# Choosing tokens and running the last experts: two stages made into one

## The chip, the cores and the metric

The kernel runs on one core of a Trainium2 chip. The metric is device time of one execution in microseconds. Its engines are TensorE (PE in the profile, PEld for its weight loads), VectorE (DVE), ScalarE (ACT), GpSimd (POOL) and SyncE (SP, which here only issues transfers). Each engine runs its own instructions in order and waits on semaphores that others raise.

## The reference

16 sequences of 512 tokens of 128 values (8,192 tokens) go through four blocks, each added to its input: a Mamba block, eight experts of which each token takes one, an attention block with 16 heads, and 48 experts that choose their tokens. The change lies in the last block:

```
logits = xf @ Wr.T                          # 8192 x 48
vals, idx = top_k(logits.T, 256)            # each expert takes its 256 best tokens
w = softmax(vals, axis=-1)                  # over the 256 tokens of one expert
xg = xf[idx]
h = gelu(einsum('ecd,esdm->ecsm', xg, W1) + b1)     # S = 4 segments of 128
y = einsum('ecsm,esmk->ecsk', h, W2) + b2           # 4 segments of 32 give 128
out = zeros.at[idx].add(y * w)
```

`xf` is the normalised output of the attention block. All of this is float32. A token can be taken by several experts, so the experts' results are added up.

## The kernel before

Four stages follow one another; each is a block of instructions for all engines, and a stage begins when all engines have left the one before. The first (`mamba_and_experts`) and most of the second (`attention`) are not touched.

In `attention` a loop over 16 sequences works on tiles of 128 tokens. Its end matters here: VectorE writes the attention's sum to `x_all`, SP stores that to `out`, VectorE normalises it to `xl`, TensorE makes the logits, and VectorE copies them twice (`logit_copy`, L1227 and L1229): behind the row in `xl`, which SP stores to a table `token_rows` in HBM (rows of 128 + 48 values), and to `plain`, from which ordered 16-bit numbers `upper` and `lower` and a running maximum `run_max` are made.

`choose_tokens` first finds each expert's cut, the number of its 256th best token, bit by bit: 32 rounds for two halves of the experts, in which VectorE compares (`mark`), TensorE counts and VectorE narrows. Then it makes the token lists for eight experts at a time (q = 0 to 5):

- `chain(q)`, VectorE: four comparisons (L1666 to L1669), two products written with a stride (L1671, L1673), two running sums (L1675).
- `rank(q)`, TensorE: adds up across partitions; `digits(q)`, VectorE: each taken token's slot, as two hexadecimal digits.
- `heat(q, half)`, VectorE: one-hot matrices of both digits (L1697), and one times the tile number (L1702); ACT scales the other by the partition number (L1562).
- `invert(q)`, TensorE: 64 products that turn "slot of token" into "token of slot"; `collect(q)` on VectorE (L1707 to L1711); `put(q)`, TensorE: 16 products; `tokens(q)`, VectorE: the list to `slot_token` (L1717).

All six lists are made before the stage ends. No work of the experts lies beside them.

`chosen_experts` then loops over the 48 experts. GpSimd gathers an expert's 256 rows with two indirect transfers (L1841), eight experts ahead, and adds its weighted results to `out` with two more (L1851); the add of expert e waits until all earlier adds have landed, and between two adds comes the gather of expert e + 8. SP loads the expert's weights and its second bias, spread over the partitions. TensorE turns the rows (L1897), makes the four segments of the way up (L1911), and the way down with eight products in which the hidden values are the weights and `w2`, padded with zeros to 128 columns per segment, is streamed (L1918). ACT copies the turned rows and applies the GELU (L1878). The shares (the softmax over an expert's tokens) are made for four experts at a time: VectorE subtracts the maximum (L1943), ACT takes the exponential (L1873), TensorE adds up (L1903), VectorE inverts and multiplies. VectorE adds the bias (L1962) and multiplies by the share (L1968); four buffers `yw` hold results until they are added.

Of the kernel before, what the change touches and what calls it, by code (L numbers as in the profile page):

```python
# [10 lines left out]
I32 = mybir.dt.int32  # L11
# [33 lines left out]
def constants(nc, ctx, prefix, specs, cst):  # L45
# [22 lines left out]
    ("b1", [P, NE1, SEG], F32, "e_b1"))  # L68
# [822 lines left out]
def attention(nc, c, w, loaded, x_all, keys, run_max, NB):  # L891
# [4 lines left out]
    with ExitStack() as ctx:  # L896
# [36 lines left out]
        xl = sb("xl", [P, TPB, ROW])  # L933
        xl_t = sb("xl_t", [P, SEQ])
        plain = sb("plain", [P, TPB, NE1])
# [53 lines left out]
        row_done = sem("row_done")  # L989
# [15 lines left out]
        def _(sp):  # L1005
            for dst, src in c["last"][0]:
                sp.dma_start(dst, src).then_inc(c["last"][1], 16)
            with sp.Fori(0, NB) as i:

                sp.wait_ge(x3_done, i + 1)  # L1010
                sp.dma_start(out_t[:, bass.ds(i * TPB, TPB), :],
                             x_all[:, bass.ds(i * TPB, TPB), :]).then_inc(x3_stored, 16)
                sp.wait_ge(row_done, i + 1)
                sp.dma_start(rows_t[:, bass.ds(i * TPB, TPB), :], xl[:, :, :]).then_inc(row_stored, 16)
# [114 lines left out]
        def _(dve):  # L1129
# [94 lines left out]
            def logit_copy(i):  # L1224
                dve.wait_ge(logits_made, i + 1)
                lg = m_ps[:, 0:TPB * NE1].rearrange("p (t e) -> p t e", e=NE1)
                dve.tensor_copy(xl[:, :, P:ROW], lg).then_inc(row_done, 1)  # L1227
                dve.wait_ge(run_maxed, i) if not isinstance(i, int) or i else None
                dve.tensor_scalar(plain[:, :, :], lg, 0.0, None, ALU.add).then_inc(row_copied, 1)  # L1229

            def key(i, k):
# [3 lines left out]
                if k == 0:  # L1235
                    dve.wait_ge(row_copied, i + 1)
                    dve.sem_inc(go, 1)
                    dve.tensor_scalar(number[:, :, :], plain[:, :, :].bitcast(I32), 31, 2 ** 31 - 1,
                                      ALU.arith_shift_right, ALU.bitwise_and).then_inc(numbered, 1)
                    dve.wait_ge(numbered, 2 * i + 1)  # L1240
                    dve.tensor_tensor(number[:, :, :], number[:, :, :], plain[:, :, :].bitcast(I32),
# [6 lines left out]
                if k == 2:  # L1248
                    dve.tensor_reduce(high[:, :], plain[:, :, :].rearrange("p t e -> p e t"), AX.X,
# [228 lines left out]
def choose_tokens(nc, w, loaded, keys, run_max, slot_token, max_all):  # L1478
# [4 lines left out]

    NG = 2
    GE = NE1 // NG
    NPLACE = NE1 // 8
    TILES_AT_ONCE = 4
    with ExitStack() as ctx:
# [9 lines left out]
        ident, ones, ones_b, before, fresh, code, part, tile_no, e_mask, place, _ = (  # L1498
            w[spec[0]] for spec in CHOICE_CONSTANTS)
        upper, lower = keys  # L1500

        second = sb("second", [P, NG, NTILE, GE], U16)
        marks = sb("marks", [P, NG, NTILE, GE], BF16)
        above = sb("above", [P, NG, NTILE, GE], U16)
# [3 lines left out]
        bit = sb("bit", [P, NG, GE])  # L1508

# [11 lines left out]
        coded = sb("coded", [P, NTILE, 2, 128], BF16)  # L1521
        token = sb("token", [P, 16, 8])
        spread = sb("spread", [P, 16, 2, 8])
        top = sb("top", [NE1, 1])
        top_diag = sb("top_diag", [NE1, NE1])

        n_ps = pb("n_ps", [P, NG, SEQ])
        r_ps = pb("r_ps", [P, 2, 8, NTILE])
        o_ps = pb("o_ps", [P, SEQ])
        i_ps = pb("i_ps", [P, SEQ])  # L1530
        m_ps = pb("m_ps", [P, SEQ])
# [4 lines left out]
        cut = sem("cut")  # L1536
        topped = sem("topped")
        top_t = sem("top_t")
        filled = sem("filled")
# [8 lines left out]
        placed = sem("placed")  # L1548
        block = ctx.enter_context(nc.Block())

        HT = NTILE // 2

        @block.scalar
        def _(act):
            act.wait_ge(loaded, 16 * len(CHOICE_CONSTANTS))
            act.activation(tile_full[:, :, :], tile_no[:, :].unsqueeze(2).to_broadcast([P, NTILE, P]),
                           ACT.Copy).then_inc(filled, 1)
            for q in range(NPLACE):
                for hf in range(2):
                    act.wait_ge(hots, 2 * q + hf + 1)  # L1560
                    tl = slice(hf * HT, (hf + 1) * HT)
                    act.activation(coded[:, tl, 0, :], hot_b[:, tl, :, :].rearrange("p t a e -> p t (a e)"), ACT.Copy,  # L1562
                                   scale=part[:, 0:1]).then_inc(coded_s, 1)

        @block.tensor
        def _(pe):
            pe.wait_ge(loaded, 16 * len(CHOICE_CONSTANTS))

# [9 lines left out]
            def rank(q):  # L1578
# [3 lines left out]
                for k in range(2):  # L1582
                    out = r_ps[:, k, :, :].rearrange("p e t -> p (e t)")
# [502 lines left out]
```

## Time and profile before

| | |
|---|---|
| median of 3 runs | 3974.84 us (3974.39 to 3976.37) |
| profiled execution | 3972.35 us, of which the span is 3970.5 us |
| busy in the span | PE 85%, PEld 61%, DVE 69%, ACT 56%, POOL 69% |
| mean granted clock of TensorE | 0.94 |

The span runs from the first instruction to the last. [...] "x2" in a timeline counts records; a float32 product leaves two. In a row, what stands in brackets or behind the bar is the idle time of the engine just before, and what ended it. Busy shares are means over stages that have different limits, so they say little by themselves; the stages are to be looked at one by one.

### The profile page before, as it was taken

The page shows a single profiled execution, that of the slowest core. Times are in us where ns is not written, and L with a number is a line of the kernel's source. Part 1 is how long each engine was busy: PE and PEld are TensorE (multiplying, and loading weights), DVE is VectorE, ACT ScalarE, POOL GpSimd, SP SyncE. Part 2 cuts the span into 40 slices and gives each one's busy share as a digit, 9 for nine tenths or more (in the row PEclk, how much of TensorE's full clock was granted, in tenths as well). Part 3 has the DMA queues.
Part 4 walks back from the last instruction along what each step waited for, and adds up shares of the span by engine and source line. Part 5 has one row for each costly group of instructions (what it writes and reads, how often), then busy time and mean ns, then how long its engine had stood idle before and what let it go on. Part 6 is the DMA issues. An engine that isn't in the chain of part 4 may idle for free. (4 is left out here: it accounts for less than half of the span.)

```text
span 3970.5 us, 71873 instructions
## 1 busy us (share of the span) xinstructions
PE 3356.7 (85%) x25625; PEld 2408.7 (61%) x25625; DVE 2750.2 (69%) x4212; ACT 2226.2 (56%) x4232; POOL 2733.0 (69%) x1789
## 2 busy tenths in 40 slices
PE   3877878877877999999999999999999996466764
PEld 1333434433434777777777777777777775355664
DVE  4888888888884766676666766676666766995111
ACT  5778878878873555555555555555555552023442
POOL 3776776776762877887788877887787872003776
PEclk8899999999997999999999999999999998867887
DMA  3000000000000000000000000000000000002553
GB/s 120 32 23 32 32 21 32 32 21 33 31 22 16 1 8 8 4 5 8 8 4 5 8 8 8 4 5 8 8 4 5 8 8 7 1 1 63 112 104 64
DMA packets 92407, 91.61 MB, mean 23 GB/s; under 512 B 34688, under 2 KB 73216, under 8 KB 92032
## 3 DMA queue, kind: packets, MB, share of 16 engines
q1 hardware_dynamic: 73728, 72.94, 6.1%
q0 software_dynamic: 18432, 14.95, 2.6%
q8 instruction: 206, 3.38, 0.3%
q14 instruction: 41, 0.34, 0.0%
HBM read 71.35 MB, written 16.52 MB: 22 GB/s over the span
## 5 line engine op out<-in xcount | busy, mean ns | idle before, releaser
L1042 POOL TENSOR_SCALAR b_probs<-b_probs,b_inv 128x512 f32<-128x512 f32 x1024 | 1586.1, 1568 | 393.3 <-DVE b_inv L1199 391.6
L1078 ACT ACTIVATE b_probs<-b_s_ps,b_neg_max 128x512 f32<-128x512 f32 x1024 | 695.2, 693 | 680.1 <-DVE b_neg_max L1194 680.1
L340 POOL TENSOR_TENSOR choice_place<-a_h,a_c_row 128x1024 f32<-128x1024 f32 x256 | 546.2, 2139 | 255.2 <-DVE a_h L683 246.7
L1194 DVE TENSOR_REDUCE b_neg_max<-b_s_ps 128x2 f32<-128x1024 f32 x512 | 601.9, 1217 | 93.1 <-PE b_s_ps L1354 93.1
L683 DVE TENSOR_TENSOR_SCAN a_h<-key_home,a_drive 128x1024 f32<-128x1024 f32 x256 | 585.5, 2287 | 33.8 <-ACT key_home L482 0.9
L779 PE MATMUL a_y_ps<-choice_place,a_ident_f 128*128 128x512 f32 x1024 | 531.7, 644 | 56.3 <-POOL choice_place L340 43.2
L1366 PE MATMUL b_pt_ps<-attention_ident,b_probs 128*128 128x128 f32 x4096 | 559.0, 279 | 8.6 <-POOL b_probs L1042 8.4
L1354 PE MATMUL b_s_ps<-b_k_t,b_q_t 64*128 64x256 f32 x4096 | 512.8, 390 | 20.1 <-issue 18.1
L1366 PEld LDWEIGHTS b_pt_ps<-attention_ident,b_probs 128*128 128x128 f32 x4096 | 438.4, 141 | 139.5 <-issue 112.7
L1378 PEld LDWEIGHTS b_o_ps<-b_probs_t,b_v 128*64 128x64 f32 x8192 | 443.5, 137 | 115.0 <-ACT b_probs_t L1085 72.8
L1378 PE MATMUL b_o_ps<-b_probs_t,b_v 128*64 128x128 f32 x8192 | 505.3, 276 | 0.0
L1354 PEld LDWEIGHTS b_s_ps<-b_k_t,b_q_t 64*128 64x128 f32 x4096 | 375.7, 187 | 168.3 <-issue 116.0
L1204 DVE COPY b_probs_t<-b_pt_ps 128x512 f32<-128x512 f32 x512 | 350.8, 685 | 166.2 <-PE b_pt_ps L1366 162.2
L1085 ACT ACTIVATE b_probs_t<-b_pt_ps 128x512 f32<-128x512 f32 x512 | 304.1, 594 | 281.7 <-PE b_pt_ps L1366 278.2
L779 PEld LDWEIGHTS a_y_ps<-choice_place,a_ident_f 128*128 128x128 f32 x1024 | 192.1, 200 | 245.6 <-issue 149.6
L678 DVE TENSOR_TENSOR a_drive<-a_du,a_b_ps 128x1024 f32<-128x1024 f32 x256 | 313.4, 1224 | 26.8 <-POOL a_du L328 4.4
L1841 POOL DMA_INDIRECT d_xg<-token_rows,slot_token x96 | 95.3, 993 | 335.7 <-issue 335.1
L1199 DVE RECIPROCAL b_inv<-b_sums 128x2 f32<-128x2 f32 x512 | 87.0, 172 | 224.1 <-ACT b_probs L1078 224.1
L772 PE MATMUL a_b_ps<-a_proj,a_pick_b 128*128 128x512 bf16 x256 | 102.9, 402 | 139.7 <-DVE a_drive L678 139.4
L1078 ACT ACTIVATION_READ_ACCUMULATOR b_probs<-b_s_ps,b_neg_max 128x1 f32 x1024 | 214.8, 210 | 0.1
L481 ACT ACTIVATE key_home<-a_delta,a_a_neg 128x512 f32<-128x512 bf16 x256 | 183.4, 716 | 29.6 <-DVE a_h L683 23.3
L1918 PE MATMUL d_y_ps<-d_w,d_hid 128*128 128x128 f32 x768 | 131.6, 300 | 75.9 <-ACT d_hid L1878 75.9
(234 smaller groups left out, 4934.9 us busy)
## 6 DMA issues: line engine op xcount, KB each, us to landing
a_c_row<-a_c_rows SPq DMA_DIRECT2D x64, 512.0 KB, 3.8
d_w<-in_e_w SPq DMA_DIRECT2D x48, 256.0 KB, 2.7
token_rows<-b_xl SPq DMA_DIRECT2D x16, 352.0 KB, 3.3
out<-x_all SPq DMA_DIRECT2D x16, 256.0 KB, 2.3
d_w<-in_e_w SPq DMA_DIRECT2D x48, 64.0 KB, 3.0
d_b<-in_e_b SPq DMA_DIRECT2D x48, 64.0 KB, 3.9
d_xg<-token_rows,slot_token POOLq DMA_INDIRECT x96, 2.6
out<-d_yw,slot_token POOLq DMA_INDIRECT x96
```

Source lines behind the costliest of these rows:

```text
L340: pool.tensor_tensor(hc[:, n % 2, :, :], h[:, n % 4, :, :], c_row[:, n, :].unsqueeze(1).to_broadcast([P, 2, SEQ]), ALU.mult).then_inc(hc_m ...
L678: dve.tensor_tensor(drive[:, :, :], du[:, par, :, :], b_ps[:, :].unsqueeze(1).to_broadcast([P, 2, SEQ]), ALU.mult).then_inc(drove, 1)
L683: dve.tensor_tensor_scan(h[:, n % 4, :, :].rearrange("p a b -> p (a b)"), decay[:, n % 4, :, :].rearrange("p a b -> p (a b)"), drive[:, :, ...
L779: ins = pe.matmul(y_ps[:, k, :], ident_f[:, :], hc[:, n % 2, k, :], start=n == 0, stop=n == NST - 1)
L1042: pool.tensor_scalar(probs[:, g % 4, h, :], probs[:, g % 4, h, :], inv[:, g % 4, h:h + 1], None, ALU.mult).then_inc(evened, 1)
L1078: ins = act.activation(probs[:, g % 4, h, :], s_ps[:, g % 2, h, :], ACT.Exp, bias=neg_max[:, g % 2, h:h + 1], accum_out=sums[:, g % 2, h:h ...
L1085: act.activation(probs_t[:, g % 4, 0, :, :], pt_ps[:, 0, :, :], ACT.Copy).then_inc(turn_out_act, 1)
L1194: dve.tensor_reduce(neg_max[:, g % 2, :], s_ps[:, g % 2, :, :], AX.X, ALU.max, negate=True).then_inc(maxed, 1)
L1204: dve.tensor_copy(probs_t[:, g % 4, 1, :, :], pt_ps[:, 1, :, :]).then_inc(turn_out_dve, 1)
L1354: ins = pe.matmul(s_ps[:, g % 2, h, cols], q_t[own_rows, j % 2, t * P:(t + 1) * P], k_t[own_rows, j % 2, cols], start=half == 0, stop=half ...
L1366: ins = pe.transpose(pt_ps[:, h, kt, :], probs[:, g % 4, h, kt * P:(kt + 1) * P], ident[:, :])
L1378: ins = pe.matmul(o_ps[h * DH:(h + 1) * DH, t * P:(t + 1) * P], v[:, j % 2, kt, h * DH:(h + 1) * DH], probs_t[:, g % 4, h, kt, :], start=k ...
```

## The change

`choose_tokens` and `chosen_experts` become one stage.

- The search is as before. In its first rounds the experts' maxima are spread to all partitions; GpSimd subtracts them from all logits (kept now in the place of `x_all`, once that is stored), ACT takes the exponential, and SP writes the result to the 48 last values of each row of the table. So a gathered row brings its exponentials along; the sum over an expert's tokens is two products of TensorE with one column.
- Only list 0 is made ahead of the first gather. List 1 is made in pieces during experts 0 to 4; list q of the others from expert 8q - 16 on, in twelve steps (`steps`). The products of `chain` read with a stride and write without; its comparisons are now `test`.
- Gathers go four experts ahead, not eight. A buffer of gathered rows is free when its expert's result is weighed.
- The way down has `w2` as the weights (32 columns for each segment, placed at columns 0, 32, 64 and 96) and the hidden values streamed, so the result has the outputs on the partitions. ACT adds the second bias (a constant, no longer loaded per expert), TensorE turns the result back, and VectorE multiplies by exponential and inverse sum.

```diff
 # logit_copy, VectorE, attention
-                dve.tensor_copy(xl[:, :, P:ROW], lg).then_inc(row_done, 1)
-                dve.wait_ge(run_maxed, i) if not isinstance(i, int) or i else None
-                dve.tensor_scalar(plain[:, :, :], lg, 0.0, None, ALU.add).then_inc(row_copied, 1)
+                dve.wait_ge(x3_stored, i * 16 + 16)
+                dve.tensor_scalar(plain(i), lg, 0.0, None, ALU.add).then_inc(row_copied, 1)
...
+        def steps(e):
+            return [(q, e - (8 * q - 16)) for q in range(2, NPLACE) if 0 <= e - (8 * q - 16) < 12]
...
 # SyncE
+                wait(sp, downed, e - RW + 1)
+                sp.dma_start(w1[:, k, :, :], cst["e_w1"][e, :, :, :]).then_inc(w_in[k], 16)
+                sp.dma_start(w2[:, k, :, :], cst["e_w2"][e, :, :, :]).then_inc(w_in[k], 16)
+            sp.wait_ge(raised, 1)
+            sp.dma_start(rows.rearrange("(t p) d -> p t d", p=P)[:, :, P:ROW], logits).then_inc(rows_done, 16)
...
 # GpSimd
+            def gather(e):
+                if e % 8 == 0:
+                    pool.wait_ge(slotted, e // 8 + 1)
+                wait(pool, weighed, e - RX + 1)
...
+            pool.wait_ge(top_out, 1)
+            pool.tensor_tensor(logits, logits, top_row[:, :].unsqueeze(1).to_broadcast([P, NTILE, NE1]),
+                               ALU.subtract).then_inc(lowered, 1)
+            pool.wait_ge(rows_done, 16)
+            for e in range(LEAD):
+                gather(e)
+            for e in range(NE1):
+                add(e)
+                if e + LEAD < NE1:
+                    gather(e + LEAD)
...
 # ScalarE
+            def y_out(e):
+                act.wait_ge(downed, e + 1)
+                wait(act, turned, e - 1)
+                act.activation(y[:, e % 2, :], y_ps[:, 0:2 * P], ACT.Identity, bias=b2[:, e:e + 1]).then_inc(y_read, 1)
...
+            for e in range(NE1):
+                for s in range(SEG):
+                    gelu(e, s)
+                    if s == 1 and e:
+                        y_out(e - 1)
+                    if s == 2 and e + 1 < NE1:
+                        turn_out(e + 1)
+                code_part(1, 0) if e == 0 else None
+                code_part(1, 1) if e == 2 else None
+                for q, k in steps(e):
+                    code_part(q, 0) if k == 6 else None
+                    code_part(q, 1) if k == 8 else None
...
 # TensorE
+            def down(e):
+                pe.wait_ge(gelued, SEG * e + SEG)
+                wait(pe, y_read, e)
+                for s in range(SEG):
+                    ins = pe.matmul(y_ps[s * SEG_OUT:(s + 1) * SEG_OUT, 0:2 * P], w2[:, e % RW, s, :],
+                                    hid[:, e % 2, s, :], start=True, stop=True, tile_position=(0, s * SEG_OUT))
+                ins.then_inc(downed, 1)
+            def turn_back(e):
+                pe.wait_ge(y_read, e + 1)
+                wait(pe, weighed, e)
+                for h in range(2):
+                    pe.matmul(back_ps[:, 2 * P:2 * P + 1], ones[:, :], xg[:, e % RX, h, P + e:P + e + 1],
+                              start=h == 0, stop=h == 1)
+                for h in range(2):
+                    ins = pe.transpose(back_ps[:, h * P:(h + 1) * P], y[:, e % 2, h * P:(h + 1) * P], ident[:, :])
+                ins.then_inc(turned, 1)
...
+            put(0)
+            rank(1)
+            turn(0)
+            for e in range(NE1):
+                up(e, 0)
+                up(e, 1)
+                down(e - 1) if e else None
+                turn(e + 1) if e + 1 < NE1 else None
+                up(e, 2)
+                turn_back(e - 1) if e else None
+                up(e, 3)
+                invert(1, 0) if e == 1 else None
+                invert(1, 1) if e == 3 else None
+                put(1) if e == 4 else None
+                for q, k in steps(e):
+                    rank(q) if k == 3 else None
+                    invert(q, 0) if k == 7 else None
+                    invert(q, 1) if k == 9 else None
+                    put(q) if k == 11 else None
...
 # VectorE
+                dve.tensor_tensor(kept[:, 1, :, :], by_expert[3], by_expert[0], ALU.mult)
+                own(dve.tensor_tensor(kept[:, 0, :, :], by_expert[2], by_expert[1], ALU.add))
...
+            def result(e):
+                dve.wait_ge(turned, e + 1)
+                dve.reciprocal(inv[:, e % 2:e % 2 + 1], back_ps[:, 2 * P:2 * P + 1]).then_inc(shared, 1)
+                dve.wait_ge(shared, e + 1)
+                wait(dve, added, 32 * (e - 3))
+                for h in range(2):
+                    ins = dve.tensor_scalar(yw[:, e % 4, h, :], back_ps[:, h * P:(h + 1) * P],
+                                            xg[:, e % RX, h, P + e:P + e + 1], inv[:, e % 2:e % 2 + 1],
+                                            ALU.mult, ALU.mult)
+                ins.then_inc(weighed, 1)
...
+            for e in range(NE1):
+                result(e)
+                heat(1, 1) if e == 0 else None
+                heat(1, 2) if e == 1 else None
+                collect(1) if e == 3 else None
+                tokens(1) if e == 4 else None
+                for q, k in steps(e):
+                    test(q) if k == 0 else None
+                    chain(q) if k == 1 else None
+                    digits(q) if k == 3 else None
+                    heat(q, k - 4) if 4 <= k <= 6 else None
+                    collect(q) if k == 9 else None
+                    tokens(q) if k == 11 else None
```

## Rows read from the trace of the kernel before

**Rows 1.** Stages: length; busy of PE, PEld, DVE, ACT, POOL; clock; DMA share; GB/s.

```profile
3330.00:3442.00 112.00, 61.20 (x1027) 51.24 (x1026) 104.41 (x268) 6.88 (x1) 0.00 (x0) 0.89 0.01 1
3442.00:3628.00 186.00, 106.28 (x606) 85.95 (x606) 163.75 (x154) 44.50 (x12) 0.00 (x0) 0.68 0.00 0
3650.00:3920.00 270.00, 190.52 (x1161) 174.02 (x1159) 48.30 (x213) 125.51 (x250) 210.25 (x162) 0.85 0.59 111
```

**Rows 2.** Chain that ended last, 3650 us to the end, by line and one piece.

```profile
by line: DMA out<-d_yw,slot_token 27.9%; issue 25.4%; POOL out L1851 21.4%; POOL d_xg L1841 6.7%; PE d_y_ps L1918 4.7%; PE d_h_ps L1911 4.1%; DVE d_yw L1968 2.6%; DMA d_xg<-token_rows,slot_token 2.5%; PE d_t_ps L1897 0.4%; ACT d_hid L1878 0
...
3799.24 4.85 DMA out<-d_yw,slot_token
```

**Rows 3.** Timeline of GpSimd among the experts: start us, us, engine, line, operation [idle].

```profile
3628.05 1.23 POOL L1841 DMA_INDIRECT d_xg<-token_rows,slot_token  x1 [306.76 <-issue]
...
3650.23 1.62 POOL L1851 DMA_INDIRECT out<-d_yw,slot_token  x1 [2.15 <-DVE d_yw L1968]
...
3731.16 1.62 POOL L1851 DMA_INDIRECT out<-d_yw,slot_token  x1 [0.30 <-issue]
...
3737.57 1.63 POOL L1851 DMA_INDIRECT out<-d_yw,slot_token  x1 [0.30 <-issue]
...
3917.44 1.62 POOL L1851 DMA_INDIRECT out<-d_yw,slot_token  x1 [0.30 <-issue]
...
3958.59 1.55 POOL L1851 DMA_INDIRECT out<-d_yw,slot_token  x1 [2.46 <-DMA out<-d_yw,slot_token]
```

**Rows 4.** Timeline of VectorE, and one row of TensorE: list making.

```profile
3326.28 0.36 DVE L1227 COPY b_xl<-b_m_ps 128x192 f32<-128x192 f32 x1 [3.83 <-PE b_m_ps L1400]
...
3442.39 0.42 DVE L1666 TENSOR_TENSOR c_tests<-key_home,c_cut_u 128x512 bf16<-128x512 int16 x1
...
3443.86 2.44 DVE L1671 TENSOR_TENSOR c_kept<-c_tests 128x512 bf16<-128x512 bf16 x1
...
3445.91 0.63 DVE L1672 TENSOR_TENSOR c_tests<-c_tests 128x512 bf16<-128x512 bf16 x1
...
3453.80 1.22 DVE L1683 SCALAR_TENSOR_TENSOR c_order<-c_r_ps,c_kept 128x1024 f32<-128x1024 f32 x1 [2.41 <-PE c_r_ps L1589]
...
3472.96 3.67 PE L1599 MATMUL c_o_ps<-c_coded,c_hot_a 128*128 128x256 bf16 x32 [1.37 <-ACT c_coded L1562]
...
3620.16 0.29 DVE L1707 COPY c_token<-c_o_ps 128x128 f32<-128x128 f32 x1 [5.04 <-PE c_o_ps L1599]
...
3626.39 0.17 DVE L1717 CAST slot_token<-c_i_ps 128x16 uint32<-128x16 f32 x1 [5.15 <-PE c_i_ps L1608]
```

**Rows 5.** Single lines: least, median and greatest ns, first and last start.

```profile
L340 POOL TENSOR_TENSOR choice_place<-a_h,a_c_row x256: 2119/2130/3112, 58.6 to 1220.7; 128x1024 f32<-128x1024 f32 x128
...
L683 DVE TENSOR_TENSOR_SCAN a_h<-key_home,a_drive x256: 2285/2287/2289, 56.3 to 1218.3; 128x1024 f32<-128x1024 f32 x128
...
L1968 DVE TENSOR_SCALAR d_yw<-d_y,d_wgt x96: 278/285/612, 3649.5 to 3940.5; 128x128 f32<-128x128 f32 x96
```

**Rows 6.** Timeline of TensorE: attention, first expert, steady experts, after two pauses.

```profile
3290.57 1.97 PE L1378 MATMUL b_o_ps<-b_probs_t,b_v 128*64 128x128 f32 x32
...
3633.09 0.69 PE L1897 MATMUL d_t_ps<-choice_ident,d_xg 128*128 128x128 f32 x2 [6.74 <-DMA d_xg<-token_rows,slot_token]
...
3652.54 0.38 PE L1897 MATMUL d_t_ps<-choice_ident,d_xg 128*128 128x128 f32 x2
3652.76 0.60 PE L1911 MATMUL d_h_ps<-d_xg_t,d_w 128*128 128x256 f32 x2
3653.19 0.61 PE L1918 MATMUL d_y_ps<-d_w,d_hid 128*128 128x128 f32 x4
...
3699.50 0.44 PE L1897 MATMUL d_t_ps<-choice_ident,d_xg 128*128 128x128 f32 x2 [2.40 <-DMA d_xg<-token_rows,slot_token]
...
3708.29 1.22 PE L1918 MATMUL d_y_ps<-d_w,d_hid 128*128 128x128 f32 x4 [7.92 <-ACT d_hid L1878]
```

**Rows 7.** Group of a line on VectorE, list making: busy us, mean ns.

```profile
L1697 DVE TENSOR_TENSOR c_hot_a<-c_slot_a,choice_code 128x4096 bf16<-128x4096 bf16 x12 | 27.5, 2288 | 0.2
```

More of the change, by code:

```diff
@@ L1475, in _, with chosen_experts @@
             logits(NB - 1)
-def choose_tokens(nc, w, loaded, keys, run_max, slot_token, max_all):
+def chosen_experts(nc, c, cst, w, loaded, keys, logits, run_max):
+    rows, out = c["rows"], c["out"]
     NG = 2
@@ L1548, in choose_tokens @@
         placed = sem("placed")
-        block = ctx.enter_context(nc.Block())
-        HT = NTILE // 2
+        w_in = [sem(f"w_in{k}") for k in range(RW)]
+        gathered = [sem(f"gathered{k}") for k in range(RX)]
+        flipped = sem("flipped")
+        flip_out = sem("flip_out")
+        upped = sem("upped")
+        gelued = sem("gelued")
+        downed = sem("downed")
+        y_read = sem("y_read")
+        turned = sem("turned")
+        shared = sem("shared")
+        weighed = sem("weighed")
@@ new lines, in chosen_experts, with wait, rows_here, half @@
+        added = sem("added")
+        block = ctx.enter_context(nc.Block())
+        def wait(engine, semaphore, count):
+            if count > 0:
+                engine.wait_ge(semaphore, count)
+        def rows_here(engine, e):
+            engine.wait_ge(gathered[e % RX], 32 * (e // RX + 1))
+        def steps(e):
+            return [(q, e - (8 * q - 16)) for q in range(2, NPLACE) if 0 <= e - (8 * q - 16) < 12]
+        def half(hf):
+            return slice(hf * HT, (hf + 1) * HT)
+        @block.sync
@@ L1553, in _, with code_part, turn_out @@
         @block.scalar
         def _(act):
+            def code_part(q, hf):
+                act.wait_ge(hots, 2 * q + hf + 1)
+                act.activation(coded[:, half(hf), 0, :], hot_b[:, half(hf), :, :].rearrange("p t a e -> p t (a e)"),
+                               ACT.Copy, scale=part[:, 0:1]).then_inc(coded_s, 1)
+            def turn_out(e):
+                act.wait_ge(flipped, e + 1)
+                wait(act, upped, SEG * (e - 1))
+                act.activation(xg_t[:, e % 2, :], t_ps[:, 0:2 * P], ACT.Copy).then_inc(flip_out, 1)
@@ L1555, in _ @@
             act.wait_ge(loaded, 16 * len(CHOICE_CONSTANTS))
+            act.wait_ge(lowered, 1)
+            act.activation(logits, logits, ACT.Exp).then_inc(raised, 1)
             act.activation(tile_full[:, :, :], tile_no[:, :].unsqueeze(2).to_broadcast([P, NTILE, P]),
                            ACT.Copy).then_inc(filled, 1)
[L1558 to L1563, printed above, removed]
+            code_part(0, 0)
@@ new lines, in _ @@
+            for k in range(3):
+                heat(0, k)
+            chain(1)
+            collect(0)
+            tokens(0)
+            digits(1)
+            heat(1, 0)
+            for e in range(NE1):
+                result(e)
+                heat(1, 1) if e == 0 else None
[9 more added lines that the diff above has]
+                    tokens(q) if k == 11 else None
```

423 lines of the change are left out of this document (146 added, 277 removed).

## The prediction

> **What bounds the kernel now.** I read the stages first, then the chain that ended last, then GpSimd's own timeline. The stages after the attention, which is not touched except for one copy, are three [rows 1]. The search for each expert's cut (3330 to 3442 us) is VectorE's: 104.41 of 112 us busy, GpSimd at nothing. The making of the token lists (3442 to 3628) is VectorE's again, 163.75 of 186 us, with GpSimd still at nothing. The experts (from 3628) are GpSimd's: 210.25 of 270 us in instructions, with 0.30 us of issue between every two; TensorE is busy 190.52 us at a granted clock of 0.85. The chain through the experts says the same: scatter transfers, issue time and GpSimd's own scatters and gathers hold over 80% of it [rows 2].
>
> GpSimd's rows give the period [rows 3]. The first gather starts at 3628.05, the first scatter ("add") at 3650.23, 22.2 us later. When nothing is late, an add follows the last after 6.41 us (3731.16 to 3737.57: two adds, two gathers, four gaps, no slack). Over the 40 periods from 3650.23 to 3917.44 the mean is 6.68 us: some adds land late, as the one issued at 3799.24, 4.85 us to landing [rows 2]. The last eight adds have no gather beside them and run at (3958.59 - 3917.44) / 7 = 5.88 us; each waits for the landing of the one before. From 3917.44 to the end of the span are 53.1 us.
>
> So the reader is to see a stage in which GpSimd has nothing to do, followed by one in which it alone sets the pace.
>
> **The change part by part.** The first list still has to be made ahead of the first gather, the other five are cut into pieces between the results. I follow the path.
>
> Attention: one copy per sequence leaves VectorE, and only the last lies on the path: 0.36 us [rows 4]. The copy that stays now also waits for the store of the same tiles; behind it stand the keys, and TensorE's next projections wait for it. VectorE already waits there, 3.83 us in the last sequence, for logits that come after the normalising and the transposes, so the store has that cover and I cost it at nothing; without it each of 16 sequences would pay up to a landing, which for the slow add was 4.85 us. The list making began at 3442.4, so at 3442.0 now.
>
> Inside the search GpSimd subtracts 3,072 values per partition. Its nearest row is 2.13 us for 1,024 [rows 5], so 6.4 us, beside 112 us. If it shut VectorE out for all that time, 6.4 us would be added; but VectorE's scan with two inputs keeps 2285 to 2289 ns next to those subtract-like instructions, so I take 0. The exponential is one ACT instruction in the same cover. The table's 8,192 pieces of 192 bytes are then written: in the 22.2 us before the first add 2,048 larger rows were gathered, at which pace it would take at most 89 us of the cover. At the single-gather pace (256 rows in 5.04 us, [rows 3, 6]) it would be 161 us and the first gather 25 us late; I take 0, because those 5.04 us are mostly one transfer's latency.
>
> First list. Before, the second half of the inversion ended at 3472.96 + 3.67 = 3476.6 [rows 4]. Two products with a strided result, 2.44 us each, are turned so that the result is contiguous; the nearest row, contiguous throughout, is 0.63 us. Bounds 0.42 and 2.44; I take 0.63, so 3.6 us saved together. The four comparisons for the second list go into the 2.41 us in which VectorE waits for the ranks: nothing. So the inversion ends at 3472.7. From there to the list the last group's rows give 3620.16 to 3626.56, 6.4 us: 3479.1. The first gather follows 0.3 us later with no stage boundary between: 3479.4, against 3628.05. This is the gain: 149 us, less what follows.
>
> First add. Four experts are gathered ahead, not eight, and no shares of four experts need to be ready. Rows land 5.0 us after the first gather [rows 6]; then come a turn at the low clock (0.69), two ways up, four GELUs, 3.71 us of ACT's coding for list 1 (44.5 us over 12, [rows 1]) in front of expert 1's GELUs, the way down, the bias, the turn back and the result. I estimate 20 us; bounds 14 (no coding in front) and 22.2 as before. First add at 3499.4.
>
> The period. GpSimd issues what it did. 44 adds have a gather behind them instead of 40, since it runs four ahead. The question is whether others keep up.
>
> TensorE, at the high clock [rows 6]: a way up 0.43 us, a turn 0.22. The way down becomes four products with 32 columns of weights and 256 streamed. The trace has no such tile; the nearest is the attention's 64-column one, where 16 products of 128 columns take 1.97 us against 16 x 0.22 = 3.5 one after another, so two run at a time. Bounds 0.44 (four at a time) and 1.76 (one); I take 0.88. The turn back adds 0.22 and two products of one column, about 0.32 each by the 16 placing products in 5.15 us [rows 4]. Sum 1.72 + 0.88 + 0.22 + 0.22 + 0.64 = 3.7 us per expert. The lists add 106.28 / 6 = 17.7 us per eight experts, 2.2 each, at a mean clock of 0.68. Together 5.9, under 6.41. The clock has reason to stay high: a pause of 2.40 us did not lower it (the next turn 0.44 against 0.38), one of 7.92 did (1.22 against 0.61 for the way down). That long pause came while ACT stood before the exponential of four experts' shares; this step is gone from the stage.
>
> VectorE: 163.75 / 6 = 27.3 us per eight experts, 3.4 each, plus a result (two instructions of 0.285 [rows 5] and a reciprocal), about 1.1: 4.5. Its largest piece is two of 2.29 us [rows 7]; with a result 5.7 us, still inside a period. ACT has the coding, 2 x 3.71 per eight, against a copy, four GELUs and a bias: well inside.
>
> The lead of four: rows of expert e+4 land 3.8 + 5.0 = 8.8 us after add e starts. TensorE waits for the rows of e+6 (two periods later) before it turns e+4 back, so add e+4 can start at 2 periods + 8.8 + 1.5 (turn, up, turn back) + 1.0 (result and hand-over) = 2 periods + 11.3 after add e. It is wanted after 4. This holds for any period above 5.7 us. A list's last piece stands behind result 8q-5, one expert ahead of the gather that needs it.
>
> So the period lies between 6.41 and 6.68. The loads are spread (before, TensorE's bursts released four experts' weights together), 320 KB per expert rather than 384, which speaks for the lower end; list pieces speak for the higher. I take 6.55.
>
> Sum: 3499.4 + 44 x 6.55 = 3787.6; from the first add without gather the old 53.1 less four periods of 5.88: 29.5; span 3817.1. The profiled run took 1.85 us more than its span, so 3818.9, and the median of the runs stands 2.5 above the profiled run: 3821 us, 3.9% under 3974.84.
>
> **Rivals.** *Late adds or a shared port* (3867). VectorE's list pieces now run beside GpSimd's descriptors. For: one of the old results took 612 ns instead of 285 beside them. Against: GpSimd's own two-input instruction kept 2119 to 2130 ns beside VectorE's scan. If every one of the six 2.29 us pieces held a GpSimd instruction for half its length and the shorter ones for a little, 8 us per list, the period would be 7.6 (6.55 + 8/8): 44 x 1.05 = 46 us more; landings of 4.85 us in every other period would do the same. [...]
>
> [...]
>
> *The lists are not hidden* (3961). If each of five lists came late by VectorE's whole 28 us, the gain would go back but for 12 us. Against: the expert of slack above.
>
> *Slower* (4048): the four 32-column products run one after another and the clock stays low. 2 x (1.72 + 1.76 + 0.22 + 0.22 + 0.64) = 9.1, plus 2.2 to 3.0 for the lists, 11.7 us: 44 x 5.15 = 227 more. The change loses from a period of (3970.5 - 29.5 - 3499.4) / 44 = 10.04 us on. For: nothing in the trace shows a 32-column tile. Against: the 64-column pairs.
>
> **How the numbers follow.** Forecast 0.62, late adds or port 0.23, low clock 0.08, lists not hidden 0.02, slower 0.05. The range is 3806 (period 6.41 and a first add 5 us sooner, with some clearance) to 3872 (the first rival, with a little of the 6.4 us for the subtraction); it leaves out the other three and a remainder. About 0.2% is what a measurement of this kernel can tell from no change: faster 0.94, same 0.01, slower 0.05.
>
> **What would show it.** Right: the first gather near 3479; the first add near 3499; adds 6.4 to 6.7 us apart; a span near 3817; granted clock over 0.85 among the experts; no long VectorE wait between list pieces. The port: GpSimd's gathers above 1.0 and adds above 1.67 us while VectorE heats. The low clock: ways up at 0.85 us from start to start. Wrong altogether: adds 10 us apart, or a gap ahead of every eighth gather.

## Result and profile after

The changed kernel takes 3882.8 us (median of 4 runs, 3879.4 to 3885.8) against 3975.6 in the same comparison: a ratio of 0.9766 with a 95% interval of 0.9749 to 0.9783. It is faster, by 93 us and not by the forecast 154; the time lies above the range.

The path was the forecast one, and so was the engine that sets the end. The span is 3877.6 us where the prediction had 3817.1, 60.5 more, and the difference stands at two places: the first gather came 9.1 us late, and the 44 periods behind the first add were 7.78 us long and not 6.55, 54.1 us together. The first add came 17.3 us after the first gather (2.7 sooner than forecast), the tail was as forecast.

Stages of the changed kernel, with the columns of [rows 1]: the search, the experts while lists are made, the experts after the last list.

```profile
3330.00:3446.00 116.00, 58.16 (x995) 48.60 (x995) 108.45 (x262) 9.68 (x2) 6.67 (x1) 0.91 0.12 26
3506.00:3775.00 269.00, 206.51 (x1256) 145.75 (x1261) 134.27 (x202) 115.91 (x206) 214.14 (x132) 0.81 0.41 78
3775.00:3848.00 73.00, 57.70 (x305) 37.86 (x308) 11.57 (x39) 29.96 (x68) 57.48 (x46) 0.79 0.50 97
```

GpSimd is busy 214 of 269 us while lists are made, about what it was before [rows 1], but in that time it gets through fewer experts. Its timeline, which answers to [rows 3], tells why. L1627 is a gather, L1637 an add; the second number is the length.

```profile
3488.49 1.23 POOL L1627 DMA_INDIRECT c_xg<-token_rows,c_slot_token  x1 [141.87 <-DVE c_slot_token L1916]
...
3505.82 3.42 POOL L1637 DMA_INDIRECT out<-c_yw,c_slot_token  x1 [4.42 <-DVE c_yw L1925]
...
3565.02 2.98 POOL L1627 DMA_INDIRECT c_xg<-token_rows,c_slot_token  x1 [0.30 <-issue]
...
3815.85 1.62 POOL L1637 DMA_INDIRECT out<-c_yw,c_slot_token  x1 [0.30 <-issue]
...
3822.27 1.62 POOL L1637 DMA_INDIRECT out<-c_yw,c_slot_token  x1 [0.30 <-issue]
...
3847.95 1.63 POOL L1637 DMA_INDIRECT out<-c_yw,c_slot_token  x1 [0.30 <-issue]
```

Without a list the period is 6.42 us (3815.85 to 3822.27; before it was 6.41), the add 1.62. Beside a list an add took 3.42 and a gather 2.98. VectorE's timeline in the same two places (L1881 makes a one-hot matrix, L1901 multiplies one by the tile number; these are the long pieces of a list):

```profile
3505.46 2.28 DVE L1901 TENSOR_TENSOR c_coded<-c_hot_b,c_tile_full 128x4096 bf16<-128x4096 bf16 x1
3507.66 2.28 DVE L1881 TENSOR_TENSOR c_hot_a<-c_slot_a,choice_code 128x4096 bf16<-128x4096 bf16 x1
...
3564.87 2.28 DVE L1881 TENSOR_TENSOR c_hot_b<-c_slot_b,choice_code 128x4096 bf16<-128x4096 bf16 x1
```

The add of 3505.82 began under the piece that ended at 3507.74, and itself ended at 3509.24, 1.5 us later: it did nearly all of its 1.6 us of work after that end, although the next piece (from 3507.66 on) was running by then. The gather of 3565.02 ended at 3568.00, 0.85 us after the piece that ended at 3567.15. Every transfer of this profile that a long piece held by over 0.3 us ends so, an add 1.44 to 1.50 us and a gather 0.82 to 0.90 after the piece under which it began. The pieces keep the 2.29 us of [rows 7]; the transfer waits. Counted over every transfer from the first add to the last with a gather behind it, 3505.82 to 3847.95 (a gather at 0.995 us and an add at 1.60 taken as unheld), the lengths add up to 43.2 us too much, and the gaps beyond 0.30 us to 16.9. 44 x 6.41 + 43.2 + 16.9 = 342.1 us, which is the whole distance.

The search shows the other loss. GpSimd's and VectorE's timelines at the subtraction, two fences:

```profile
3339.94 6.67 POOL L1642 TENSOR_TENSOR x_all<-x_all,c_top_row 128x3072 f32<-128x3072 f32 x1 [17.31 <-DVE c_top_row L1947]
```

```profile
3338.36 0.18 DVE L1833 TENSOR_SCALAR c_bit<-c_count 128x24 f32<-128x24 f32 x1
...
3340.06 6.59 DVE L1833 TENSOR_SCALAR c_bit<-c_count 128x24 f32<-128x24 f32 x1
```

A VectorE instruction of 24 elements per partition, 0.18 us elsewhere, took 6.59 and ended at 3346.65, 0.04 us after the subtraction. It is on the path, since VectorE sets the search.

VectorE's list making, which answers to [rows 4]:

```profile
3449.55 0.42 DVE L1850 TENSOR_TENSOR c_tests<-key_home,c_cut_u 128x512 bf16<-128x512 int16 x1
...
3451.47 1.05 DVE L1859 TENSOR_TENSOR c_kept<-c_tests 128x512 bf16<-128x512 bf16 x1
...
3487.33 0.17 DVE L1916 CAST c_slot_token<-c_o_ps 128x16 uint32<-128x16 f32 x1 [4.89 <-PE c_o_ps L1738]
```

The 9.1 us up to the first gather: tests begin at 3449.55, 7.55 us behind the forecast 3442.0, 6.41 of it the held instruction (the search itself began 0.70 us later than before in this execution, where the forecast had it 0.36 sooner); from there to the gather it is 38.94 us and not 37.4, which is 0.84 for the two products (1.05 us each, not 0.63) and 0.7 because the gather followed its list after 1.0 us, not 0.3.

### The profile page after: what moved, and what is told of

It is laid out like the page before. It is cut to its first block and busy times, and to the rows that moved or that the text cites. A ratio compares the mean times of both kernels' runs of the same rounds, so it can differ in the third digit from the quotient of the medians.

```text
span 3877.6 us, 71418 instructions
## 1 busy us (share of the span) xinstructions
PE 3317.8 (86%) x25436; PEld 2329.2 (60%) x25505; DVE 2725.9 (70%) x4099; ACT 2214.4 (57%) x4247; POOL 2786.3 (72%) x1790
## 5 line engine op out<-in xcount | busy, mean ns | idle before, releaser
L780 PE MATMUL a_y_ps<-choice_place,a_ident_f 128*128 128x512 f32 x1024 | 523.6, 636 | 71.1 <-POOL choice_place L341 46.7
L1355 PE MATMUL b_s_ps<-b_k_t,b_q_t 64*128 64x256 f32 x4096 | 512.8, 390 | 20.7 <-issue 18.7
L1627 POOL DMA_INDIRECT c_xg<-token_rows,c_slot_token x96 | 120.6, 1256 | 170.8 <-DVE c_slot_token L1916 141.9
L1637 POOL DMA_INDIRECT out<-c_yw,c_slot_token x96 | 174.5, 1818 | 56.6 <-issue 25.6
## 6 DMA issues: line engine op xcount, KB each, us to landing
token_rows<-x_all SPq DMA_DIRECT2D x1, 1536.0 KB, 11.3
```

The costliest lines, as they stand in the source:

```text
L780: ins = pe.matmul(y_ps[:, k, :], ident_f[:, :], hc[:, n % 2, k, :], start=n == 0, stop=n == NST - 1)
L1355: ins = pe.matmul(s_ps[:, g % 2, h, cols], q_t[own_rows, j % 2, t * P:(t + 1) * P], k_t[own_rows, j % 2, cols], start=half == 0, stop=half ...
```

## Experiments

Three theories went in. Theory 1: VectorE's two-input pieces hold GpSimd's transfers ("port" below is short for that; that what the two have in common is a port of SBUF is this theory's guess, and the runs show only who waits for whom). Theory 2: results come late of themselves (lead, place of the list pieces, clock). Theory 3: the subtraction held the search.

**Slots in PSUM.** The slot digits and tile numbers are copied as packed words into the two PSUM banks of the ranks, which are free between digits and next ranks; the pieces read one operand there.

```
+ r_bf = [r_words[:, k, :].bitcast(BF16) ... for k in range(2)]
+ dve.tensor_single_scalar(r_words[:, 0, :].bitcast(I32)..., words[:, 0:2, :], 0, ALU.bitwise_or)
- hot(hot_a, slot_a, 0)
+ hot(hot_a, pa_ps, 0)
...
- hot_b[:, half(hf), :, :]..., tile_full[:, half(hf), :], ALU.mult
+ hot_b[:, half(hf), :, :], tile_ps[:, half(hf), :].unsqueeze(2).to_broadcast(...), ALU.mult
```

> One operand of each of the six long list pieces (two hots and the tile product, halved) is read from PSUM, so that VectorE's pieces have one SBUF input and GpSimd's indirect transfers run beside them. Theory 1 (one SBUF port pair is shared: a VectorE piece with two SBUF inputs holds GpSimd's next transfer until it ends): beside the pieces gathers come back to about 1.0 us and adds to 1.6; of the 43 us by which transfers were stretched between the first add and the last with a gather behind it some 34 go (the rest stands beside the scan, the products and the slot digits, which keep their SBUF inputs); time about 3850 us if the pieces keep 2.3 us, about 3865 if they become twice as long. Theory 2 (the periods are long because results come late: a lead of four, list pieces queued ahead of a result, TensorE's lower clock): nothing gained, 3880 to 3895, since VectorE has two copies more per list and no piece less.

Measured: 3864.3 us, ratio 0.9726 (0.9710 to 0.9743), an interval that lies below the changed kernel's. GpSimd's groups among the experts in the changed kernel (busy us, mean ns | idle and its releasers), then those and one kind of piece in this kernel:

```profile
L1637 POOL DMA_INDIRECT out<-c_yw,c_slot_token x96 | 174.5, 1818 | 56.6 <-issue 25.6 <-DVE c_yw L1925 24.4 <-DMA out<-c_yw,c_slot_token 6.5
L1627 POOL DMA_INDIRECT c_xg<-token_rows,c_slot_token x96 | 120.6, 1256 | 170.8 <-DVE c_slot_token L1916 141.9 <-issue 27.7 <-DVE c_yw L1925 0.6
```

```profile
L1641 POOL DMA_INDIRECT out<-c_yw,c_slot_token x96 | 159.0, 1656 | 77.5 <-DVE c_yw L1937 46.0 <-issue 22.7 <-DMA out<-c_yw,c_slot_token 8.8
L1631 POOL DMA_INDIRECT c_xg<-token_rows,c_slot_token x96 | 97.3, 1013 | 171.2 <-DVE c_slot_token L1928 142.2 <-issue 27.7 <-DMA out<-c_yw,c_slot_token 0.9
L1891 DVE TENSOR_TENSOR c_hot_a<-c_r_ps,choice_code 128x4096 bf16<-128x4096 bf16 x12 | 27.4, 2283 | 0.1
```

Gathers are back at 1013 ns and adds at 1656, and the pieces are as fast as before. Counted as above, the excess length falls from 43.2 to 7.2 us: 36 us belonged to the long pieces (28 of them behind the first add, so 1.3 each), as theory 1 says. But the idle ahead of transfers rises from 16.9 to 35.3, behind late results: half of the gain went back, and the time is at the upper of the two values expected though the pieces kept their speed. The 7.2 us that are left stand, in this trace, under shorter VectorE instructions whose inputs still lie in SBUF: comparisons, products, running sums and the slots. Both theories have a share, and theory 2 had been hidden behind theory 1.

**No subtraction.** The exponential reads the logits as they are; GpSimd's instruction goes.

```
- pool.tensor_tensor(logits, logits, top_row[...].to_broadcast([P, NTILE, NE1]), ALU.subtract).then_inc(lowered, 1)
...
- act.wait_ge(lowered, 1)
+ act.wait_ge(top_out, 1)
```

> GpSimd's subtraction of the highest logit is left out (the shares are ratios, so only the scale of the exponentials changes); all else as in the changed kernel. Theory 3 (the subtraction held VectorE's narrowing of the search for 6.4 us): the narrowing takes 0.2 us as its neighbours do, first gather about 6.5 us sooner after the stage's start, time about 3876. Rival (it lay in slack, another wait takes its place): under 1 us gained, 3882.

Measured: 3875.5 us, ratio 0.9752 (0.9736 to 0.9769), an interval that overlaps the changed kernel's; the rows decide. The group of the held line, with its 64 instructions, in the changed kernel and in this one:

```profile
L1833 DVE TENSOR_SCALAR c_bit<-c_count 128x24 f32<-128x24 f32 x64 | 17.8, 278 | 2.2
```

```profile
L1830 DVE TENSOR_SCALAR c_bit<-c_count 128x24 f32<-128x24 f32 x64 | 11.4, 178 | 2.2
```

6.4 us went from VectorE's line; from VectorE's last normalising in the attention to the first gather it is 160.1 us, in the changed kernel 165.8. Theory 3 holds.

**Pieces of the same length by themselves.** On the kernel with slots in PSUM, three versions put two pieces of 2.28 us behind each result of experts 36 to 43, where no list is made. They differ only in where the pieces read.

```
+ if 36 <= e < 44:
+     hot(hot_a, slot_a, 0); own(hot(hot_b, slot_b, 0))      # both inputs SBUF
...
+     hot(hot_a, pa_ps, 0); own(hot(hot_b, pb_ps, 0))        # one SBUF, one PSUM
...
+     own(dve.tensor_copy(hot_a, hot_b)) twice, 128x8192     # one SBUF input, a copy
```

> The kernel with slots in PSUM, and in each of experts 36 to 43, where no list is made, two more VectorE pieces of 128x4096 behind the result with both inputs in SBUF (their results are not used). Theory 1: the transfers beside them stretch as in the changed kernel, 2 to 3 us per expert, 16 to 24 us more than without. Theory 2: 4.6 us of pieces and a result of 1.1 stay under the period of 6.4, so at most some 4 us more, and the transfers keep 1.0 and 1.6 us.

> As the run with two pieces of 128x4096 behind the results of experts 36 to 43, but each piece takes its first input from PSUM and one from SBUF. Theory 1: no transfer is stretched; the time is that of the kernel with slots in PSUM, within 3 us, if the pieces keep 2.3 us, and late results (8 x 2 to 3 us) if they take twice that. Theory 2: the same time as with both inputs in SBUF.

> As the runs with two pieces behind the results of experts 36 to 43, but the pieces are copies of 128x8192 from SBUF to SBUF, with one input. If only a second SBUF input holds GpSimd: transfers keep 1.0 and 1.6 us and the time is 3866 (slots in PSUM with such pieces from PSUM: 3866.5), as long as a copy takes at most 2.7 us. If copies that read SBUF faster than one element per cycle take the shared ports too, as VectorE's 128x24 scalar operation of 0.18 us that was held for 6.6 us beside GpSimd's subtraction suggests: transfers stretch as beside two SBUF inputs, 3880 to 3890.

Measured: 3887.3, 3866.5 and 3894.3 us, one run each. The groups in the stretch with these pieces, one fence for each version in this order:

```profile
L1641 POOL DMA_INDIRECT out<-c_yw,c_slot_token x14 | 28.5, 2037 | 4.3 <-issue 4.3
L1631 POOL DMA_INDIRECT c_xg<-token_rows,c_slot_token x14 | 25.1, 1792 | 4.3 <-issue 4.3
L1891 DVE TENSOR_TENSOR c_hot_a<-c_packed,choice_code 128x4096 bf16<-128x4096 bf16 x8 | 18.3, 2282 | 0.0
```

```profile
L1641 POOL DMA_INDIRECT out<-c_yw,c_slot_token x17 | 27.2, 1599 | 5.4 <-issue 5.4
L1631 POOL DMA_INDIRECT c_xg<-token_rows,c_slot_token x16 | 15.9, 996 | 4.9 <-issue 4.9
L1891 DVE TENSOR_TENSOR c_hot_a<-c_r_ps,choice_code 128x4096 bf16<-128x4096 bf16 x8 | 18.2, 2279 | 0.0
```

```profile
L1631 POOL DMA_INDIRECT c_xg<-token_rows,c_slot_token x13 | 35.0, 2696 | 4.0 <-issue 4.0
L1641 POOL DMA_INDIRECT out<-c_yw,c_slot_token x12 | 22.1, 1844 | 3.7 <-issue 3.7
L1976 DVE COPY c_hot_a<-c_hot_b 128x8192 bf16<-128x8192 bf16 x7 | 16.0, 2282 | 0.0
```

With equal VectorE time the period was about 9.0 us beside two SBUF inputs, 6.4 beside one SBUF and one PSUM input, 10.1 beside the copies. In none is there idle beyond the issue gaps: no result is late, the transfers themselves are longer. The first difference, 20.7 us for 16 pieces, is 1.3 us each, the price that the first experiment gave. The copy shows that one SBUF input is no safe ground (1844 and 2696 ns per add and gather, beside the pieces with one PSUM input 1599 and 996): 8,192 elements in 2.28 us is twice the elements of the two-input piece. At what pace a copy begins to hold transfers is not shown.

**The lists in quarters.** TensorE's timeline with slots in PSUM, where two results came late, then one row of ACT's:

```profile
3676.04 4.62 PE L1734 MATMUL c_o_ps<-c_coded,c_hot_a 128*128 128x256 bf16 x32
...
3681.45 0.64 PE L1766 MATMUL c_y_ps<-c_hid,c_w 128*32 128x256 f32 x8
...
3685.19 0.64 PE L1766 MATMUL c_y_ps<-c_hid,c_w 128*32 128x256 f32 x8
...
3688.52 1.22 PE L1759 MATMUL c_h_ps<-c_xg_t,c_w 128*128 128x256 f32 x2 [2.33 <-ACT c_hid L1672]
...
3691.56 5.37 PE L1734 MATMUL c_o_ps<-c_coded,c_hot_a 128*128 128x256 bf16 x32
```

```profile
3684.41 3.70 ACT L1661 ACTIVATE c_coded<-c_hot_b,choice_part 128x4096 bf16<-128x4096 bf16 x1
```

An expert alone takes 3.74 us of TensorE (3681.45 to 3685.19, at a granted clock of 1.00). Two of these four carry an inversion of 4.6 and 5.4 us as well, and between them ACT's coding stands in front of two GELUs, so that TensorE waits 2.33 us. In the 30 us from 3676.0 on TensorE was busy 27.4. The x8 of a way down are its four products; likewise the 192 products of the way up in the kernel before left 384 records (L1911), its 96 turns one each (L1897). The edit cuts inversion and coding into quarters behind four experts (the second list's likewise, behind experts 1 to 3):

```
- invert(q, 0) if k == 7 else None
- invert(q, 1) if k == 9 else None
- put(q) if k == 11 else None
+ invert(q, k - 7) if 7 <= k <= 10 else None
+ put(q) if k == 12 else None
...
- code_part(q, 0) if k == 6 else None
- code_part(q, 1) if k == 8 else None
+ code_part(q, k - 6) if 6 <= k <= 9 else None
```

It was run with slots in PSUM, with slots in SBUF, and with slots in PSUM and no subtraction.

> Slots in PSUM as before, and a list's inversion on TensorE (64 products) and its coding on ScalarE in four quarters behind four experts, not in two halves behind two; the collecting one expert, the placing one expert later. Theory 2b (with the port free, the periods of 7.2 to 9.1 us, four of every eight, come from TensorE: 4.6 and 5.4 us of inversion in one expert on top of 3.75 to 6, and 3.7 us of coding in front of two GELUs, which the lead of four can't even out): those periods fall to 6.4 to 6.8, some 14 us go, time about 3850. [...]

> The same quarters, but with both inputs of VectorE's pieces in SBUF as in the changed kernel. If the port alone sets the periods there (GpSimd is the busy one, results wait for it): stretch stays near 43 us between the first add and the last with a gather behind it and the time stays within 4 us of 3882. If late results add to it: down by the 6 us of idle that the changed kernel shows ahead of adds after its first five experts, 3876 at best.

> Slots in PSUM, quarters, and no subtraction on GpSimd. If the three causes add up: 6.5 us below the run with slots in PSUM and quarters, about 3843. If the subtraction's 6.5 us come back as a wait elsewhere: the same time as that run.

Measured: 3856.8 us (ratio 0.9713, 0.9696 to 0.9729), 3883.4 (0.9773, 0.9757 to 0.9790) and 3851.3 (0.9689, 0.9673 to 0.9705). With the port free the idle, counted as above, is 25.2 us in the profile with quarters and 35.3 in the one without; the difference is less than the 14 expected, and the two intervals overlap. In the run of all three, which has the same quarters, the count is 37.5, while the three kernels with extra pieces, which have slots in PSUM and no quarters, all lie at 34.6 to 35.1. So a gain by the quarters is not shown, nor that the two lumps on TensorE are what makes these results late. With the port shared they gave nothing: excess length 43.4 us as before, idle 29.9. All three together are faster than the changed kernel by the two intervals, 0.9689 against 0.9766. Of these 31.5 us, by the medians, 18.5 came with the slots in PSUM alone and 7.3 with the subtraction left out alone.

**The placing in halves, and TensorE kept busy.** In the run of all three a period of 11 to 13 us remained in each of three lists. TensorE's row there and the add that waited:

```profile
3699.47 6.85 PE L1741 MATMUL c_o_ps<-c_spread,choice_place 128*128 128x16 f32 x32
```

```profile
3713.19 1.62 POOL L1641 DMA_INDIRECT out<-c_yw,c_slot_token  x1 [6.44 <-DVE c_yw L1938]
```

```
- put(q) if k == 12 else None
+ put(q, 8 * (k - 11), 8 * (k - 10)) if k >= 11 else None
```

and, in a second kernel, products ahead of a turn in experts without a list piece:

```
+ for _ in range(16):
+     pe.matmul(t_ps[:, 2 * P:4 * P], ones_b[:, :], fresh[:, 0:4, :]..., start=True, stop=True)
```

> As the run with all three changes, and the 16 placing products of a list (4.0 to 6.9 us in one expert on TensorE, with a period of 11.3 to 12.6 us behind them three times) in two halves behind two experts. Theory 2b (what lies bunched on TensorE in one expert makes its result late): the three long periods of 11 to 12.6 fall to 7 to 9, some 10 us go, time about 3841. Rival (the wait moves to the collecting in front of the first half): no gain, 3851.

> The same, and in front of a turn, in experts without a list piece, 16 products of 128x256 into an unread half of the turn's bank, so that TensorE does not pause while it waits for rows (their results are not used). [...] Theory 2b alone (place of the pieces decides, not the clock): no change, or some us more, since 16 products of 0.11 us lie ahead of a turn.

Measured: 3850.9 us (0.9692, 0.9675 to 0.9708) and 3851.4 (0.9680, 0.9664 to 0.9697): no difference from each other or from the run of all three that can be told. In the profile with halves no period of those three lists is above 8.2 us, but one of 12.1 stands in the first of the four lists, where there was 9.3 before: the long period moved as much as it went. The fillers raised the clock in two of three stages, here from 3537 us on (with halves alone, then with fillers; the clock is the third number from the end):

```profile
3537.00:3648.00 111.00, 94.21 (x556) 66.56 (x556) 59.24 (x91) 53.81 (x100) 79.89 (x60) 0.80 0.46 86
3648.00:3765.00 117.00, 93.65 (x648) 67.25 (x645) 61.00 (x100) 60.78 (x117) 91.05 (x70) 0.93 0.51 97
3765.00:3817.00 52.00, 37.21 (x192) 23.69 (x192) 7.18 (x24) 21.31 (x49) 42.14 (x33) 0.80 0.51 94
```

```profile
3537.00:3648.00 111.00, 91.69 (x639) 66.62 (x640) 60.57 (x95) 54.03 (x101) 82.72 (x63) 0.92 0.49 89
3648.00:3765.00 117.00, 96.83 (x673) 73.36 (x673) 59.91 (x96) 56.60 (x108) 87.00 (x66) 0.90 0.48 92
3765.00:3817.00 52.00, 46.81 (x331) 30.79 (x330) 7.25 (x25) 21.88 (x50) 38.65 (x31) 0.96 0.50 97
```

A clock of 0.90 to 0.96 bought no time over 0.80 to 0.93, and with it periods of 9.0, 11.6 and 10.6 us still stand beside the last three lists: the clock alone is not what made these periods long. The fillers are work ahead of a turn themselves, so the time shows only what is left after their cost.

**The second list first, and a lead of three.** Both on the kernel with halves.

```
+ for c in range(4):
+     invert(1, c)
+ put(1)
  turn(0)
- invert(1, 0) if e == 1 else None   (and the pieces beside experts 0 to 4)
...
- LEAD = 4
+ LEAD = 3
```

> The run with placing in halves, and the second list made whole before the first expert, not beside experts 0 to 3. Theory 2b (the second list's pieces on TensorE, within four experts, make the first four periods 9 to 14 us): these periods fall to 6.4 to 7.5, some 14 to 17 us less, and the first add comes later by what of the pieces the four gathers do not cover, 8 to 15 us; time 3843 to 3851. Rival (the pipeline's start: rows land late, TensorE is at its lower clock after the lists): the first four periods stay at 9 us or more and the time rises by 8 to 15 us.

> The run with placing in halves, and gathers three experts ahead, not four. By the sum of the prediction (the add of expert e+lead at two periods and 11.3 us after the add of e) a lead of three gives periods of 11.3 us, some 200 us more, about 4050; with four the floor is 5.7. If the sum was too high and a lead of three is enough: 6.4 to 7 as before, about 3851.

Measured: 3858.2 us (0.9712, 0.9696 to 0.9728) and 4058.8 (one run). GpSimd's adds with the second list made first:

```profile
3481.24 1.23 POOL L1631 DMA_INDIRECT c_xg<-token_rows,c_slot_token  x1 [160.98 <-DVE c_slot_token L1925]
...
3520.24 1.89 POOL L1641 DMA_INDIRECT out<-c_yw,c_slot_token  x1 [28.11 <-DVE c_yw L1934]
...
3529.24 1.62 POOL L1641 DMA_INDIRECT out<-c_yw,c_slot_token  x1 [0.30 <-issue]
...
3535.64 1.62 POOL L1641 DMA_INDIRECT out<-c_yw,c_slot_token  x1 [0.30 <-issue]
```

The first four periods fell from 10.6, 9.8, 8.7 and 13.8 us to 9.0, 6.4, 6.6 and 7.3: it was the second list that made them long. But the first add came 39.0 us after the first gather and not 15.8, 23 us for the 8 to 15 expected, and the time is no better. With three ahead:

```profile
3640.36 1.62 POOL L1641 DMA_INDIRECT out<-c_yw,c_slot_token  x1 [5.65 <-DVE c_yw L1939]
...
3652.15 1.63 POOL L1641 DMA_INDIRECT out<-c_yw,c_slot_token  x1 [5.67 <-DVE c_yw L1939]
```

The period is 11.8 us, where the prediction's sum for the lead gives 11.3.

## Why the prediction was wrong

*First list.* Forecast 3479.4 for the first gather, 3488.5 measured. The step that failed is the subtraction, taken at 0 with 6.4 as the other end: it cost 6.4. The ground for the 0, the scan beside a GpSimd instruction [rows 5], did not bear on it, as the period below shows. The two strided products, 0.63 taken of 0.42 to 2.44, measured 1.05. The four comparisons were hidden as said. The table's write, taken at 0, landed 11.3 us after its issue and never showed on the path.

*First add.* 20 us taken, 17.3 measured.

*TensorE.* 3.7 us per expert at the high clock, 3.74 measured; the way down, taken at two tiles at a time, is 0.57 from start to start (3681.45 to the next turn at 3682.02), so nearer to the 0.44 of four at a time than to 0.88. With lists 5.9 us per period: 206.5 us over 269 is 6.0 per 7.78. The mean was right, but the 3.74 was taken at a granted clock of 1.00: behind the lists, at 0.79, TensorE was busy 57.7 us over eleven periods, 5.2 each. What the sum missed is that a list's 17.7 us stand in a few experts. Of the 16.9 us of idle in the changed kernel, 11 stand ahead of its second to fifth add, and the run with the second list first shows that this list made them; that the other lists' lumps make the rest, and the more that comes once the port is free, is argued from one timeline.

*The lead of four.* Right, by the run with three (11.8 us measured, 11.3 by the sum).

*The period.* This is the step that failed most. 6.55 us had no price for the port, that is for transfers held by VectorE's pieces: 44 x 0.98 us of held transfers were missing, and 44 x 0.38 of late results, against 44 x 0.14 of allowance. The rival "late adds or a shared port" had the held transfers and, with 8 us per list, their size: 43.2 us over 44 adds is 7.9 per eight; since the 8 came from a guess of half a piece each, the close fit is partly luck. It was put at 0.23, and the forecast at nothing, on the ground that GpSimd's two-input instruction kept its time beside VectorE's scan [rows 5]. The two do overlap; GpSimd's row and VectorE's, in the kernel before:

```profile
510.89 2.12 POOL L340 TENSOR_TENSOR choice_place<-a_h,a_c_row 128x1024 f32<-128x1024 f32 x1
```

```profile
511.81 2.29 DVE L683 TENSOR_TENSOR_SCAN a_h<-key_home,a_drive 128x1024 f32<-128x1024 f32 x1
```

The times are true, but the row was misread. The scan's second input, `a_drive`, is made by `drive = pb("drive", [P, 2, SEQ])`, and `pb` makes a tile in PSUM. The scan thus has one SBUF input, like the pieces that held nothing in the runs above. The kernel before also has a VectorE instruction with both inputs in SBUF (L622, on `ln1` and `ser`) beside the same GpSimd line. Its line, then GpSimd's timeline and VectorE's:

```profile
L622 DVE TENSOR_TENSOR a_lp<-a_ln,a_ser x16: 1224/2693/2722, 49.3 to 1134.8; 128x1024 bf16<-128x1024 f32 x16
```

```profile
618.00 2.12 POOL L340 TENSOR_TENSOR choice_place<-a_h,a_c_row 128x1024 f32<-128x1024 f32 x1
```

```profile
618.50 2.70 DVE L622 TENSOR_TENSOR a_lp<-a_ln,a_ser 128x1024 bf16<-128x1024 f32 x1 [0.95 <-ACT a_ln L475]
```

Its least time, 1.22 us, is that of the first one, with no GpSimd instruction beside it. Here it began 0.50 us behind GpSimd's instruction, took 2.70 and ended at 621.20, 1.08 us after GpSimd's end at 620.12. So the price of the pair stood in the trace; what set the scan apart was the place of its operand, not the kind of GpSimd instruction. What the rival's 3867 lacks against 3882.8 is the late first gather (9.1) and 10.7 of late results beyond the 6.2 allowed for, less 2.7 for the first add and 3.0 by which it put the holds too high: 14.1 of 15.8.

Put side by side: two pieces with both inputs in SBUF gave a period of 9.0 us, with one in PSUM 6.4, copies 10.1. With both inputs in SBUF the 1.22 us instruction took 2.70 beside GpSimd's, and the scan with one input in PSUM kept its 2.29. The operation of 0.18 us that was held for 6.59 has one tile as input, like the copies.

*The clock.* The sign "over 0.85 among the experts" failed, with 0.81 beside the lists and 0.79 behind them. In the kernel before the granted clock was 1.00 from 3652 to 3660 us, with a turn of 0.38 us and a way up of 0.60, and 0.50 from 3628 to 3640, with 0.69 and 1.22: these are the high and the low clock of the prediction. The low clock, 0.08 among the chances, did not come: TensorE was busy 5.2 us of a period of 6.42 at 0.79, and the stages of the experts shown here lie between 0.79 and 0.96. A clock of 0.90 to 0.96 changed nothing in the time. *Lists not hidden* and *slower* did not come either; no gap stood ahead of an eighth gather.

What stays open: where one of a pair shown waited, it was the later one, but a long piece that begins under a running transfer is not held (3554.23 under the add of 3552.84; all 36 pieces of the changed kernel lie between 2278 and 2294 ns), and why is not known; whether the quarters gain anything; and which piece makes the single late results of 4 to 6 us in the last kernels, of which only the placing was taken up.

## What to carry to other kernels

An idle engine beside a busy one is not free room until the pair is priced: take the price from a row in which these two kinds of instruction stand side by side, with their operands in the same memories, and look up in the kernel whether each operand lies in SBUF or PSUM. Where there is no such row, let the bound from the other side keep its chance. Try an operand in PSUM: here it freed the other engine (gathers from 1256 to 1013 ns, adds from 1818 to 1656) at no cost in the piece's speed (2284 and 2283 ns), and the writes into PSUM took 0.43 and 0.68 us per list. When a shared resource is freed, look at once for what is late next; a mean load under the period says nothing where the load comes in lumps and the lead is a few steps.

## Not expected of the hardware

In the changed kernel GpSimd's indirect transfers waited for VectorE's pieces with two SBUF inputs to end (a gather of 0.97 us took 2.98, an add of 1.6 took 3.42), while the pieces kept 2.28; beside GpSimd's element-wise instructions it was VectorE that waited, 6.59 us for 0.18 and 2.70 for 1.22. A comparison with one bf16 operand in PSUM was as fast as with both in SBUF (2283 and 2284 ns for 4,096 elements). Four products with 32 columns of weights and 256 streamed took 0.57 us together, one with 128 columns 0.43 (3682.29 to 3682.72).
